# Expert FFN written out as one pipeline over 24 blocks, next block's rows transposed a block ahead, branch behind W1 step 0

## The diff under test

All experts are written out, as one list of 24 blocks on every engine; there is no hardware loop left. xgT has a second pair of buffers, and the next block's transposes go one each behind steps 8 to 11 of the block. Only steps 1 to 15 of W1 and 0 to 14 of W2 stay inside the branch. Step 0 of W1 of the next block and step 15 of W2 of the block stand outside, always with three tiles, in the order W1 step 0 of block n+1, load of the branch's value, W2 step 15 of block n, branch. The gather of block n+2 can start when the transposes of block n+1 are done. The slot products go in eight groups of four tiles instead of four of eight. Slot numbers and gates alternate between two buffers, with no copy between them, and small routing tables share the space of xg and ys.

```diff
@@ engine programs, cut @@
 GpSimd:
-            gather(0, gid[0], slots_next, 1)
-            expert(0, True)
-            with pool.Fori(1, E - 1) as e:
-                expert(e, True)
-            expert(E - 1, False)
+            gather(0)
+            gather(1)
+            for n in range(NBLOCKS):
+                if n + 2 < NBLOCKS:
+                    gather(n + 2)
+                scatter(n)
 ACT and DVE, in each step f of block n, behind the split of psH:
+                    c = turned(n, f)
+                    if c is not None:
+                        split_x(n + 1, c)
 DVE:
-                    y_out(e, k)
+                    if f == 0 and n:
+                        y_out(n - 1)
 TensorE:
-            def expert_block(e, k, nxt, tiles):
-
-                more = k < NBLK - 1 or nxt
-                n, k2 = NBLK * e + k + 1, (k + 1) % NBLK
-                for f in range(FCH):
-                    hidden(e, k, f, cols(k) if tiles == BLK else tiles * 128)
-                    if f == FCH - 1 and more:
-                        turn(n, k2, 0)
-                        turn(n, k2, 1)
-                    if f:
-                        output(e, k, f - 1, tiles)
-                    if k == 1 and nxt and f in (4, 6, 8, 10):
-                        slot_product(e + 1, (f - 4) // 2)
-                if more:
-                    turn(n, k2, 2)
-                    turn(n, k2, 3)
-                output(e, k, FCH - 1, tiles)
+            def steps_from_one(n, tiles):
+
+                e, k = divmod(n, NBLK)
+                for f in range(1, FCH):
+                    hidden(n, f, tiles)
+                    c = turned(n, f)
+                    if c is not None:
+                        turn(n + 1, c)
+                    if k == 1 and e + 1 < E and 4 <= f < 4 + GROUPS:
+                        slot_product(e + 1, f - 4)
+                    output(n, f - 1, tiles)
...
-            expert(0, True)
-            with pe.Fori(1, E - 1) as e:
-                expert(e, True)
-            expert(E - 1, False)
+            hidden(0, 0, BLK)
+            full = more(0)
+            for n in range(NBLOCKS):
+
+
+                with pe.If(full == 1):
+                    steps_from_one(n, BLK)
+                with pe.Else():
+                    steps_from_one(n, BLK - 1)
+                if n + 1 < NBLOCKS:
+                    hidden(n + 1, 0, BLK)
+                    full = more(n + 1)
+                output(n, FCH - 1, BLK)
```

More of the change, by code:

```diff
@@ L904, in flat @@
     return ap.rearrange("p e t -> p (e t)")
-STEPS = NBLK * FCH
 PIECES = 4
 WPAIRS = FCH // 2
-QUART = NT // 4
 EARLY = 2
@@ L1144 @@
 TILES = ((0, 1, 8), (2, 3, 7), (4, 5, 6))
+NBLOCKS = E * NBLK
+GROUP = 4
+GROUPS = NT // GROUP
+SLOT_STEPS = 5
+TURN_AT = 8
 def tile_rows(k, t):
@@ L1164, in experts @@
         w1, w2 = T["w1"], T["w2"]
-        xg, xT = sb("xg", [128, BLK, D]), [sb(f"xgT_{k}", [128, DCH, BLK * 128], F32R) for k in ("hi", "lo")]
+        xg, ys = T["xg"], T["ys"]
+        xT = [[sb(f"xgT{i}_{k}", [128, DCH, BLK * 128], F32R) for k in ("hi", "lo")] for i in range(2)]
         hT = [sb(f"hT_{k}", [128, 2, BLK * 128], F32R) for k in ("hi", "lo")]
-        ys = sb("ys", [128, BLK, D])
-        onehot, moves = sb("onehot", [R, 2, QUART, 128], F32R), sb("moves", [R, NT, CAPT, 4], F32R)
-        eq_t, before, pos_i = sb("eq_t", [R, NT, CAPT]), sb("before", [R, E, NT]), sb("pos_i", [R, 2, E, NT], I32)
+        onehot, moves = sb("onehot", [R, 2, GROUP, 128], F32R), sb("moves", [R, NT, CAPT, 4], F32R)
+        eq_t = sb("eq_t", [R, NT, CAPT])
+        before, pos_i = T["before"], T["pos_i"]
         slot, gsum = sb("slot", [128, CAPT, 4]), sb("gsum", [128, 3, CAPT])
-        gid = [sb(f"gid_{k}", [128, CAPT], I32) for k in ("next", "now")]
-        sid = [sb(f"sid_{k}", [128, CAPT], I32) for k in ("next", "now")]
-        gate = [sb(f"slot_gate_{k}", [128, CAPT]) for k in ("next", "now")]
+        gid = [sb(f"gid{i}", [128, CAPT], I32) for i in range(2)]
+        sid = [sb(f"sid{i}", [128, CAPT], I32) for i in range(2)]
+        gate = [sb(f"slot_gate{i}", [128, CAPT]) for i in range(2)]
         psY, psH, psX, psI = [psum(f"psY{i}") for i in range(BLK)], [psum("psH0"), psum("psH1")], [psum("psX0"), psum("psX1")], psum("psI")
@@ L1180, in experts @@
         marks, placed, prep = sem("marks"), sem("placed"), sem("prep")
[L1181 to L1184, removed]
+        eq_done, moves_done, onehot_done, slot_mm, slot_step, slots_ready = (
+            sem("eq_done"), sem("moves_done"), sem("onehot_done"), sem("slot_mm"), sem("slot_step"), sem("slots_ready"))
+        cleared = sem("y_cleared")
         block = ctx.enter_context(nc.Block())
@@ L1188, in cols, with refresh, turned @@
             return sum(tile_rows(k, t) for t in range(BLK))
[L1190 to L1195, removed]
+        def refresh(n, f):
+            e, k = divmod(n, NBLK)
+            if n == 0:
+                return (0, BEFORE + f // 2, 2 * (f % 2)) if f < 2 * (WPAIRS - BEFORE) else None
+            if k == NBLK - 1 and f >= 2 and e + 1 < E:
+                return e + 1, (f - 2) // 2, 2 * (f % 2)
             if k == 0 and f < 2:
-                return WPAIRS - 1, 2 * f
+                return e, WPAIRS - 1, 2 * f
             return None
+        def turned(n, f):
+            return f - TURN_AT if n + 1 < NBLOCKS and 0 <= f - TURN_AT < DCH else None
         @block.sync
         def _(sp):
[L1202 to L1211, removed]
+            for e in range(E):
+                for pair in range(EARLY if e == 0 else 0, WPAIRS):
+                    sp.wait_ge(T["w_lo_done"], PIECES * (WPAIRS * e + pair - 1))
+                    load_pair(sp, T, A, e, pair)
             sp.wait_ge(scattered, 16 * CAPT * E)
@@ L1215, in _, with gather, scatter @@
         def _(pool):
-            def gather(k, ids, sem, value):
-                held(pool, passed, sem, value)
+            def gather(n):
+                e, k = divmod(n, NBLK)
+                if k == 0:
+                    pool.wait_ge(slots_ready, e + 1)
+                if n:
+                    pool.wait_ge(x_mm, DCH * n)
                 for t in range(BLK):
-                    n = tile_rows(k, t)
-                    c = TILES[k][t]
+                    m, c = tile_rows(k, t), TILES[k][t]
                     nc.gpsimd.indirect_dma_start(
[L1223 to L1227, removed]
+                        out=xg[0:m, t, :], out_offset=None, in_=A["xn2"],
+                        in_offset=bass.IndirectOffsetOnAxis(ap=gid[e % 2][0:m, c:c + 1].bitcast(U32), axis=0)).then_inc(gathered, 16)
+            def scatter(n):
+                e, k = divmod(n, NBLK)
                 for t in range(BLK):
-                    n = tile_rows(k, t)
-                    c = TILES[k][t]
+                    m, c = tile_rows(k, t), TILES[k][t]
+                    pool.wait_ge(y_done, BLK * n + t + 1)
                     nc.gpsimd.indirect_dma_start(
[L1232 to L1244, removed]
+                        out=A["out"], out_offset=bass.IndirectOffsetOnAxis(ap=sid[e % 2][0:m, c:c + 1].bitcast(U32), axis=0),
+                        in_=ys[0:m, t, :], in_offset=None, compute_op=ALU.add).then_inc(scattered, 16)
             for pair in range(EARLY_LO, POOL_PAIRS):
@@ L1248, in _, with split_x @@
                     split_pair_lo(nc.gpsimd, T, 0, pair, j)
-            gather(0, gid[0], slots_next, 1)
-            expert(0, True)
-            with pool.Fori(1, E - 1) as e:
-                expert(e, True)
-            expert(E - 1, False)
+            gather(0)
[4 more added lines that the diff above has]
+                scatter(n)
         @block.scalar
         def _(act):
[L1257 to L1263, removed]
-                    for f in range(FCH):
[L1265 to L1274, removed]
+            def split_x(n, c):
+                m = cols(n % NBLK)
+                act.wait_ge(x_mm, DCH * n + c + 1)
+                nc.scalar.activation(xT[n % 2][0][:, c, 0:m], psX[c % 2][:, 0:m], ACT.Copy).then_inc(x_hi, 1)
             for pair in range(EARLY, BEFORE):
@@ L1278, in _ @@
                     split_pair_hi(act, nc, T, 0, pair, j)
-            split_x(0, 0)
-            expert(0, True)
-            with act.Fori(1, E - 1) as e:
-                expert(e, True)
-            expert(E - 1, False)
+            for c in range(DCH):
+                split_x(0, c)
+            for n in range(NBLOCKS):
+                m = cols(n % NBLK)
+                for f in range(FCH):
+                    act.wait_ge(h_mm, FCH * n + f + 1)
+                    nc.scalar.activation(hT[0][:, f % 2, 0:m], psH[f % 2][:, 0:m], ACT.Relu).then_inc(h_hi, 1)
+                    c = turned(n, f)
+                    if c is not None:
+                        split_x(n + 1, c)
+                    r = refresh(n, f)
+                    if r:
+                        if n and r[2]:
+                            act.wait_ge(y_mm, FCH * n + f - 1)
```

(181 more changed lines are left out.)

18 lines of the change are left out of this document (6 added, 12 removed).

## What the kernel has to compute

```python
def _L0_ffn_ref(x, Wr, W1, W2):                   # W1: 8 x 512 x 2048, W2: 8 x 2048 x 512, fp32
    ...
    for e in range(N_EXPERTS):
        ...
        g_masked = jnp.where(has, gate, -jnp.inf)
        vals, idx = jax.lax.top_k(g_masked, cap)  # cap = 1120
        g = jnp.where(jnp.isfinite(vals), vals, 0.0)
        xe = xf[idx]
        h = jax.nn.relu(xe @ W1[e]) @ W2[e]
        y = y.at[idx].add(g[:, None] * h)
x = x + _L0_xattn_ref(_layernorm(x), ctx_768, mask_BxS2_bk0, ...)
x = x + _L0_ffn_ref(_layernorm(x), Wr, W1, W2)
```

## Baseline

| | |
|---|---|
| time, median of 3 runs | 2361.15 us (2360.76 to 2361.67) |
| profiled execution | span 2362.9 us, 32573 instructions |
| TensorE matmul / DVE / ACT / GpSimd busy | 2108.3 (89%) / 1001.1 (42%) / 687.1 (29%) / 511.7 (22%) |
| first W1 matmul | at 782.4 us |
| last W1 matmul | at 2344.6 us |
| instruction queue of the DMA engines | 141 packets, 2.31 MB |

### One profiled run, no edit

The page is one execution under the profiler, slowest core; times in us unless marked ns, Lnnn a source line. Parts: engine busy times, 40 slices in busy tenths (PEclk is TensorE's granted clock), DMA queues, the critical chain, the costliest instruction groups (busy, mean ns, idle before and its releaser), DMA issues.

```text
span 2362.9 us, 32573 instructions
## 1 busy us (share of the span) xinstructions
PE 2108.3 (89%) x11976; PEld 1864.8 (79%) x11977; DVE 1001.1 (42%) x2199; ACT 687.1 (29%) x1672; POOL 511.7 (22%) x551
## 2 busy tenths in 40 slices
PE   4998999889992899899899979989997998998997
PEld 3877877787771789798789869878886887987896
DVE  5666665666666334233322433331233344324221
ACT  3543453463341213212211321221122133123110
POOL 2443453354344011111010101100110110110100
PEclk9999999999995899999999989999998999999999
DMA  4122022112103214213310321240133124123111
GB/s 143 39 77 77 16 60 76 40 36 76 47 14 125 98 27 120 77 26 80 104 35 6 105 79 40 45 121 32 27 80 104 40 69 115 39 45 104 40 14 14
DMA packets 95540, 148.57 MB, mean 63 GB/s; under 512 B 7920, under 2 KB 49312, under 8 KB 95376
## 3 DMA queue, kind: packets, MB, share of 16 engines
q1 hardware_dynamic: 79632, 109.36, 14.3%
q0 software_dynamic: 15744, 36.71, 8.8%
HBM read 110.66 MB, written 35.39 MB: 62 GB/s over the span
## 4 chain that ended last, share of the span: by engine, by line
PE 62%; issue 4%; DVE 1%; ACT 0%; DMA 0%; POOL 0%; POOLq 0%; DVEq 0%; ACTq 0%
PE psH L1412 31%; PE psY L1412 29%; PE psX L1425 1%; PE psI L1454 1%; DMA xg<-xn_rows,gid_next 0%; DVE onehot L1307 0%; ACT w_hi L939 0%; ACT xgT_hi L1260 0%; DVE xgT_lo L1290 0%; POOL out_dram L1231 0%; DVE moves L1299 0%; POOL xg L1222 0%; POOLq L1154 0%; DVE ys L1341 0%; DVE eq_t L1295 0%
## 5 line engine op out<-in xcount | busy, mean ns | idle before, releaser
L1348 DVE SCALAR_TENSOR_TENSOR hT_lo<-psH,hT_hi 128x384 fp32r<-128x384 f32 (+1 forms) x384 | 209.9, 547 | 939.1 <-ACT hT_hi L1266 939.0
L1412 PE MATMUL psH<-xgT_hi,w_hi 128*128 128x384 f32 (+2 forms) x1536 | 495.4, 323 | 92.2 <-issue 92.2
L1266 ACT ACTIVATE hT_hi<-psH 128x384 fp32r<-128x384 f32 (+1 forms) x384 | 185.4, 483 | 1108.5 <-PE psH L1412 1108.4
L1412 PE MATMUL psH<-xgT_lo,w_hi 128*128 128x384 f32 (+2 forms) x1536 | 490.5, 319 | 3.5 <-issue 3.5
L1412 PE MATMUL psH<-xgT_hi,w_lo 128*128 128x384 f32 (+2 forms) x1536 | 490.5, 319 | 1.6 <-issue 1.6
L1412 PEld LDWEIGHTS psH<-xgT_hi,w_hi 128*128 128x128 f32 x1536 | 300.9, 196 | 118.2 <-issue 103.1
L1412 PE MATMUL psY<-w_hi,hT_hi 128*128 128x512 f32 (+1 forms) x992 | 392.6, 396 | 0.0
L1412 PE MATMUL psY<-w_lo,hT_hi 128*128 128x512 f32 (+1 forms) x992 | 391.6, 395 | 0.0
L1412 PE MATMUL psY<-w_hi,hT_lo 128*128 128x512 f32 (+1 forms) x992 | 391.1, 394 | 0.0
L1412 PEld LDWEIGHTS psH<-xgT_lo,w_hi 128*128 128x128 f32 x1536 | 300.8, 196 | 18.0 <-issue 5.1
L1412 PEld LDWEIGHTS psH<-xgT_hi,w_lo 128*128 128x128 f32 x1536 | 300.3, 195 | 0.0
(11 more groups left out here) (192 smaller groups left out, 2962.8 us busy)
## 6 DMA issues: line engine op xcount, KB each, us to landing
stage<-in_L_ffn_W_dram SPq DMA_DIRECT2D x128, 512.0 KB, 4.2
x_sb<-in_x_dram SPq DMA_DIRECT2D x8, 896.0 KB, 8.2
x_res<-in_x_dram SPq DMA_DIRECT2D x8, 896.0 KB, 5.8
out_dram<-x_res SPq DMA_DIRECT2D x8, 896.0 KB, 4.8
xn_rows<-xn SPq DMA_DIRECT2D x8, 896.0 KB, 4.7
c_sb<-in_ctx_dram SPq DMA_DIRECT2D x16, 375.0 KB
out_dram<-zrow SPq DMA_DIRECT2D x9, 256.0 KB, 4.4
out_dram<-ys,sid_now POOLq DMA_INDIRECT x72, 5.2
```

What stands on the lines that cost most here:

```text
L1266: nc.scalar.activation(hT[0][:, f % 2, 0:cols(k)], psH[f % 2][:, 0:cols(k)], ACT.Relu).then_inc(h_hi, 1)
L1348: nc.vector.scalar_tensor_tensor(out=hT[1][:, f % 2, 0:n], in0=psH[f % 2][:, 0:n], scalar=0.0, in1=f32(hT[0][:, f % 2, 0:n]), op0=ALU.max, ...
L1412: mm = nc.tensor.matmul(out, stationary(a, c), moving(b, c), start=first and c == chunks[0] and j == 0, stop=last and c == chunks[-1] and ...
```

## Measured

Run time went down by 3.9%.

The kernel after takes 2271.04 us (2268.47 to 2271.21) against 2361.41 us, a ratio of 0.9607 (95% interval 0.9594 to 0.9621): 90 us less, where 51 less was forecast. Its profiled execution has a span of 2266.7 us against 2362.9 us. The first W1 matmul starts at 784.4 us (before: 782.4 us) and the last at 2250.6 us (before: 2344.6 us), so the whole gain lies in the expert stage.

The account below looks back on a forecast made before the run. TensorE was taken to set the time in the experts, with holes at block boundaries. Pauses 55 plus clock 8 minus added work 14 gave 49 us less, 2312 us, stated as 2310 us, range 2285 to 2343 us.

Parts of the forecast that it names:

- Long pauses come where the loop turns and jumps follow each other closely: TensorE at borders into a new expert: pauses up to 14.84 us, against about 1 us at most boundaries inside an expert.
- One jump per block stays, at 1.5 us for each boundary, 35 us in all: TensorE's 91.2 us in front of W1 matmuls shrink to about 35 over some 24 boundaries, 55 us gained.
- The pauses are fetches held up by gathers, scatters and weight loads: TensorE's boundary pauses, 91.2 us, are instruction fetches behind jumps, delayed by transfers using the DMA engines at that moment.
- The clock gives back about 8 us: TensorE's clock dips after long pauses; with these shortened it should return another 8 us or so.
- W1 step 0 and W2 step 15 with three tiles add 14 us: In 10 two-tile blocks, both steps always run three tiles: 1.4 us more per block, 14 us in all.
- The transposes cost the same in a new place, and ACT and DVE have room: Moved transposes cost no more; ACT and DVE need about 1 us for their two splits of a step.
- A written-out program pauses about 4 us at all 24 boundaries: Strongest slower case: cold instruction fetches cost 96 us instead of 91, time about 2378 us; chance of slower 0.05.

## Looking back

### Why the gain was larger than forecast

**The main cause.** The kernel before lost 97.3 us of the expert stage in pauses of TensorE, nearly all at the borders of its 24 blocks, and the kernel after loses 13.7 us. The pauses stand where TensorE jumps; where it takes no jump there is none. The gain of 90 us has these parts (in the session of these runs 92 us, from 2363.08 to 2271.04 us; each part carries a few us of noise, and holds its share of the clock and of the added work):

- The hardware loop on TensorE: 36 us. With that loop alone written out the kernel took 2326.87 us against 2363.08 us, and the pauses fell from 97.3 to 62.8 us. Writing out the loops of the other engines as well brought no more (2329.09 us).
- The branch moved behind W1 step 0 of the next block and W2 step 15 of this one, which both stand outside of it: 40 us. With the branch put back around whole blocks and all else as in the kernel after, the time was 2311.26 us instead of 2271.04 us, and the pauses were 52.4 us instead of 13.7 us. This is the larger part.
- The kernel before with all loops written out (2329.09 us) and the kernel after with its branch around whole blocks (2311.26 us) are about 18 us apart. This belongs to the rest: transposes a block ahead into a second buffer, gathers in the middle of the block, finer slot products, no copies of slot numbers. Gathers held until the block's end alone cost about 7 us (2277.81 us). The others weren't tried one by one, so that split stays open.

**Long pauses come where the loop turns and jumps follow each other closely: half right.** The forecast named the loop's jump as what goes. In the kernel before, two of the seven long pauses, 7.82 us going into the loop and 7.96 us going out of it, already have no turn behind them. With the loop written out, 7.93 us of the longest pause (14.84 us) stayed, at a boundary where a three-tile block is followed by a two-tile one. There TensorE jumps over the two-tile code of the one block and then into the two-tile code of the next, and the kernel after with the branch put back at the block's start paused 6.36 to 7.04 us at all four such boundaries, 1.2 to 1.5 us at boundaries between three-tile blocks, 2.3 to 2.9 us between two-tile blocks, and not at all where no jump is taken.

**One jump per block stays, at 1.5 us for each boundary, 35 us in all: this step failed.** It priced a pause per boundary and overlooked what the new order puts between the jumps. (Nor is it one jump per block: a border has none, one or two by the lengths of its blocks.) The jump over the two-tile code now lies ahead of W1 step 0, the jump into it behind W2 step 15, and between them TensorE has 2.1 + 2.08 = 4.2 us of matmuls. Most of a jump's cost passes behind them: from 900 us on, where the forecast counted, 12.0 us of pauses were left, not 35, so this term gave 79.2 us and not 56. With nothing left between the jumps the pauses were 52.4 us, with only W1 step 0 (2.1 us) between them 30.7 us and the time 2289.75 us, and with both 13.7 us: more covering work, shorter pauses. Work between two jumps is only half of it, though. From the branch around whole blocks to the kernel after, the four borders with two jumps fell from 27.5 to about 7 us, but those with one jump fell by 20 us as well: the nine between three-tile blocks from 12.1 to 3 us, the five between two-tile blocks from 12.8 to 2 us. Between two-tile blocks the one jump now has W1 step 0 and W2 step 15 queued ahead of it, which fits the same account; between three-tile blocks the jump stands ahead of these two groups, and why it costs less there was not shown.

The Trainium skill (Runtime: NRT & Kernel Launch, section Instruction fetch mechanics) says that a taken branch whose target lies outside what the engine already holds forces a DMA fetch before execution goes on. The traces agree: boundaries without a jump have no pause, and two 16 KB instruction packets stand in the pause of 6.86 us, six around the one of 14.84 us. That the pause is this fetch is still an inference, as no run changed the fetch alone.

**The pauses are fetches held up by gathers, scatters and weight loads: the holding up is mostly wrong.** With the branch at the block's start, the 6.86 us pause had the DMA engines idle (share 0.01) for 3.5 us of it, and one of 6.36 us had them nearly idle (0.04) throughout. Moving the gathers back to the boundary in the kernel after added only about 9 us of pauses and 7 us of time, and the intervals touch. Other transfers seem to lengthen a pause a little; two jumps back to back make it long.

**The clock gives back about 8 us: this step failed too, by its size.** It gave about 27 us, by difference (96.2 us of span less 83.6 us of pauses plus 14 us of added work), and TensorE's busy time says the same: 13 us less with 14 us of work added. The forecast gave no working for its 8 us. A long pause leaves several microseconds of work at half the clock: after the 8.86 us pause the first 5.5 us of matmuls ran at 0.50. The two terms, 23 us more from the pauses and 19 us more from the clock, are what separates the measured 90 us from the 49 us of the sum. From 800 to 2240 us the granted clock went from 0.97 to 1.00. The Trainium skill (TensorE: Matmul & The Clock Gate, section HAM oscillation — how this bites in real kernels) describes this same second price: a pause throttles the array, and the next burst starts slowly. The trace agrees: the matmuls behind the 8.86 us pause began at 0.50 and were at 0.97 only from 5.5 us on.

**W1 step 0 and W2 step 15 with three tiles add 14 us: held as a sum over rows.** The two-tile steps are 1.43 and 1.39 us long where the three-tile ones are 2.1 and 2.08 us, and W2's group ran 1002 times instead of 992. The price was paid, and it was worth paying: taking half of it back (7 us) by moving W2 step 15 into the branch made the kernel 19 us slower.

**The transposes cost the same in a new place, and ACT and DVE have room: held as far as shown.** TensorE's waits for DVE in front of a psH matmul are 0.6 us from 900 us on. The transposes' new place was not tried by itself.

**A written-out program pauses about 4 us at all 24 boundaries: this way to a slower kernel didn't come.** Written out, and with the branch still around whole blocks, the pauses ranged from none to 7.04 us, 52.4 us in all. (Its terms, 4.8 us more of pauses and 14 us of work on 2361 us, add up to 2380 us and not 2378.)

### What to carry to other kernels

On an engine that is never idle, count the taken jumps at each border and what is queued ahead of them and between them, rather than the borders: in this program two jumps back to back cost near 7 us, one cost 1.2 to 3 us, and the same two jumps with 4.2 us of matmuls between them cost 0.5 to 2.7 us together. It can pay to do a little needless work outside of a branch (here 14 us in all) in order to have those matmuls in front of the jump. When pauses of TensorE are to be priced, add the work that runs at half the clock behind each long one.

### What was not expected of the hardware

- Pauses behind jumps don't add up evenly: 1.2 to 1.5 us or 2.3 to 2.9 us for one jump, 6.4 to 7.0 us for two in a row, and 14.84 us where a loop's turn came between the two. The reason is likely that the first fetch is covered by work already queued and the second by none; that was not tried by itself.
- The hardware loop cost TensorE 36 us, most of it in five turns of 5.3 to 6.9 us of pause each, while those of ACT, DVE, GpSimd and the DMA queue cost nothing that can be measured (2326.87 us and 2329.09 us).
- The granted clock went down in the long pauses and in some short ones: with the branch at the block's start it was 0.50 behind a pause of 2.94 us and stayed at 1.00 behind one of 2.70 us. Behind the longest pause of the kernel after, 2.4 us, it stayed at 1.00, and so it did from 800 to 2240 us.
